# Products turned in 32x32 blocks and through memory, in place of TensorE transposes

### What is the reference?

```python
xn = layernorm(x)                                # x: 1024 tokens (8 tiles of 128) x 512
s = silu(xn @ w_gate.T)                          # 1024 x 1376
s = where(rank_of_abs(s) < k smallest, 0, s)     # k = 688 of 1376 in each row
s = (s * (xn @ w_up.T)) @ w_down.T               # 1024 x 512
y = sum over the 2 experts of 16 chosen per token (4 groups, 2 kept):
        gate * ((silu(xn @ w1 + b1) * (xn @ w2 + b2)) @ w3 + b3)      # inner size 128
z = (silu(xn @ sw1 + sb1) * (xn @ sw2 + sb2)) @ sw3 + sb3             # inner size 256
out = x + s * silu(y + z)
```

### What was edited?

The 88 TensorE transposes of `s` go. VectorE transposes each masked tile in place in 32x32 blocks (`turn_blocks`, one instruction of 128x1376 for each tile): tiles 0 to 3 in the rounds of the second threshold search, in the up stage, and 4 to 7 in the expert stage. SyncE stores the blocks to a scratch tensor in device memory, 4 DMAs for each tile with runs of 32 elements (128 bytes), and loads them back whole (`load_turned`), in runs of 128 elements, into a ring of three in the space of `s`. ScalarE and VectorE split them from there. The y tiles of the full pairs, but for the last two, are stored from GpSimd's queue, and the gather of tile j+6 is issued behind the store of y tile j. Some small steps move: a `transposed_high(0)` and `transposed_low(0)` at the start, `sum_bad(1)` from j = 6 to j = 7, and `mul_h` calls among the threshold steps.

```diff
+            def store_turned(t):
+                sp.wait_ge(S["s_turned"], t + 1)
+                rows = turned[t * I:(t + 1) * I, :]
+                for q in range(0, P, BLOCK):
+                    sp.dma_start(rows[:, q:q + BLOCK].rearrange("(c a) b -> a c b", a=BLOCK),
+                                 s[q:q + BLOCK, t, :].rearrange("p (c b) -> p c b", b=BLOCK)
+                                 ).then_inc(turned_stored[t % 4], 16)
+            def load_turned(t):
+                for done in ((t, t + 1) if t < 3 else (t,)):
+                    sp.wait_ge(turned_stored[done % 4], 64 * (done // 4 + 1))
+                if t >= 3:
+                    sp.wait_ge(S["sdT_split"], 3 * (t - 2))
+                whole = (IC - 1) * P
+                sp.dma_start(turned_back(t)[:, 0:whole].rearrange("p (k m) -> p k m", m=P),
+                             turned[t * I:t * I + whole, :].rearrange("(k p) m -> p k m", p=P)
+                             ).then_inc(turned_loaded[t % 3], 16)
+                sp.dma_start(turned_back(t)[0:I_LAST, whole:], turned[t * I + whole:(t + 1) * I, :]
+                             ).then_inc(turned_loaded[t % 3], 16)
+            for t in range(HALF):
+                store_turned(t)
             sp.wait_ge(S["up_psum"], NT * NP_)
             load_down_part(0)
             load_down_part(1)
+            LOADED_AT, STORED_AT = {9: 0, 12: 1, 14: 2}, {11: 4, 13: 5, 15: 6}
             for j in range(FULL):
...
-                    sp.wait_ge(S["y_ready"], j - 1)
-                    store_y(j - 2, j % 2)
...
+                if j in LOADED_AT:
+                    load_turned(LOADED_AT[j])
+                if j in STORED_AT:
+                    store_turned(STORED_AT[j])
...
+            load_turned(3)
+            store_turned(7)
             for t in range(NT):
...
+                if t + 4 < TURNED:
+                    load_turned(t + 4)
...
-            for j in range(FULL):
+            for j in range(6):
                 gather_tokens(j)
+            for j in range(FULL - 2):
+                pool.wait_ge(S["y_ready"], j + 1)
+                pool.dma_start(slot_y[j * P:(j + 1) * P, :], y_sb[:, j % 2, :]).then_inc(full_y_stored[j % 2], 16)
+                if j + 6 < FULL:
+                    gather_tokens(j + 6)
...
+            def turn_blocks(t):
+                dve.wait_ge(S["s_masked"], t + 1)
+                dve.wait_ge(S["su_ready"], (t + 1) * NP_)
+                V.transpose(s[:, t, :], s[:, t, :]).then_inc(S["s_turned"], 1)
...
             for n in range(ROUNDS):
...
                 narrow(1, n)
+                if n < HALF:
+                    turn_blocks(n)
...
             for j in range(5 + HALF, FULL):
                 mul_h(j, j % 2)
                 for k in LOW_AFTER[j]:
                     low_down(k)
+                if HALF <= j - 5 < TURNED:
+                    turn_blocks(j - 5)
...
-                        ins = TE.transpose(bank[q][0:b - a, (k % 4) * P:(k % 4 + 1) * P], s[:, t, a:b], ident[:])
-                    ins.then_inc(S["sdT_psum"], 1)
-
-            pe.wait_ge(S["hT_ready"], n_extra * 2 + (FULL - 1))
-            transpose_products(0)
...
             for t in range(NT):
-                if t + 1 < NT:
-                    transpose_products(t + 1)
```

More of the change, by code:

```diff
@@ L64, in gated_block_kernel @@
     WARM = 14
+    BLOCK = 32
+    TURNED = 8
     WINDOW = 7
@@ L82, in gated_block_kernel @@
         slot_token_dram = nc.dram_tensor("slot_token_dram", [SLOTS, 1], I32).ap()
+        turned = nc.dram_tensor("turned", [TURNED * I, P], F32).ap()
         slot_y = nc.dram_tensor("slot_y", [SLOTS, H], F32).ap()
@@ L126, in gated_block_kernel @@
         x_early = s[:].rearrange("p t n -> p (t n)")[:, 0:HALF * H].rearrange("p (t h) -> p t h", t=HALF)
+        turned_back = lambda t: s[:].rearrange("p t n -> p (t n)")[:, t % 3 * IC * P:(t % 3 + 1) * IC * P]
         x_tiles = lambda a, b: x_early[:, a:b, :] if b <= HALF else x_late[:, a - HALF:b - HALF, :]
@@ L240, in gated_block_kernel @@
             w12_loaded0 w12_loaded1 w12_loaded2 w12_loaded3 w3_loaded0 w3_loaded1 w3_loaded2 w3_loaded3 xg_loaded0 xg_loaded1 xg_loaded2 xg_loaded3 xgT_psum xgT_ready
-            h_psum sil_ready hT_ready y_psum y_ready y_stored0 y_stored1 all_y_stored y_zero y_zeroed w12_free
-            up_psum su_ready sdT_psum sdT_high_ready sdT_split down_psum z_psum yk_loaded0 yk_loaded1 bk_loaded0 bk_loaded1
+            h_psum sil_ready hT_ready y_psum y_ready y_stored0 y_stored1 full_y_stored0 full_y_stored1 all_y_stored y_zero y_zeroed w12_free
+            up_psum su_ready s_turned turned_stored0 turned_stored1 turned_stored2 turned_stored3
+            turned_loaded0 turned_loaded1 turned_loaded2 sdT_high_ready sdT_split down_psum z_psum yk_loaded0 yk_loaded1 bk_loaded0 bk_loaded1
             x_again0 x_again1 mix_ready g_ready o_ready out_stored0 out_stored1 dve_step""".split()
@@ L249, in gated_block_kernel @@
         xg_loaded = [S[f"xg_loaded{n}"] for n in range(4)]
-        y_stored, x_again = pair_of("y_stored"), pair_of("x_again")
+        y_stored, x_again, full_y_stored = (pair_of(n) for n in ("y_stored", "x_again", "full_y_stored"))
+        turned_stored, turned_loaded = [S[f"turned_stored{n}"] for n in range(4)], [S[f"turned_loaded{n}"] for n in range(3)]
         thr_ready, act_counted = pair_of("thr_ready"), pair_of("act_counted")
@@ L265, in gated_block_kernel, with product_rows @@
         DOWN_BANKS, Z_BANKS = (3, 6), (7, 4)
+        def product_rows(t, q):
+            first, n = 4 * q * P, (min(4 * q + 4, IC) - 4 * q) * P
+            return turned_back(t)[:, first:first + n] if t < TURNED else bank[q][:, 0:n]
         LAST_BANKS = (6, 5)
@@ L391, in _ @@
                     load_down_part(3)
+                if j in LOADED_AT:
+                    load_turned(LOADED_AT[j])
+                if j in STORED_AT:
+                    store_turned(STORED_AT[j])
+            for b in range(2):
+                sp.wait_ge(full_y_stored[b], (FULL_PAIRS - 1) * 16)
+                sp.sem_inc(y_stored[b], (FULL_PAIRS - 1) * 16)
             with sp.If(n_extra > 0):
@@ L572, in _ @@
             for k in range(HC):
+                if k == 2:
+                    transposed_high(0)
                 nc.scalar.activation(proj(w_high)[:, k, I + E - LAST_COLS:], wg_last[:, k, :], ACT.Copy
                                      ).then_inc(S["w_high_ready"], 1)
-            for t in range(HALF):
+            for t in range(1, HALF):
                 transposed_high(t)
@@ L650, in copy_y @@
                 if stored is not None:
-                    act.wait_ge(y_stored[b], stored)
+                    act.wait_ge((full_y_stored if isinstance(j, int) else y_stored)[b], stored)
                 nc.scalar.activation(y_sb[:, b, :], bank[4 + b][:], ACT.Copy).then_inc(S["y_ready"], 1)
@@ L687, in product_high @@
             def product_high(t):
+                if t < TURNED:
+                    act.wait_ge(turned_loaded[t % 3], 32 * (t // 3 + 1))
+                if t >= 2:
+                    act.wait_ge(S["down_psum"], t - 1)
                 for q in range(3):
[L689 to L694, removed]
+                    cols = slice(4 * q * P, min(4 * q + 4, IC) * P)
+                    if t >= TURNED:
+                        act.wait_ge(S["sdT_psum"], 3 * (t - TURNED) + q + 1)
+                    nc.scalar.activation(sdT_high[:, t % 2, cols], product_rows(t, q), ACT.Copy
+                                         ).then_inc(S["sdT_high_ready"], 1)
             product_high(0)
@@ L772, in _ @@
             last_low(1)
+            transposed_low(0)
             last_low(2)
-            transposed_low(0)
             last_low(3)
@@ L1069, in _ @@
             dve.wait_ge(S["tile_b12_ready"], 1)
-            largest_counted(1, 0, lambda: mul_h(0, 0))
-            mul_h(1, 1)
+            mul_h(0, 0)
+            largest_counted(1, 0, lambda: mul_h(1, 1))
             largest_counted(1, 1, lambda: mul_h(2, 0))
             largest_counted(1, 2, lambda: mul_h(3, 1))
-            largest_counted(1, 3, lambda: mul_h(4, 0))
-            mul_h(5, 1)
+            mul_h(4, 0)
+            largest_counted(1, 3, lambda: mul_h(5, 1))
             exact_threshold(1)
@@ L1079, in _ @@
             general_search(1)
+            mul_h(7, 1)
             for i in range(HALF):
                 apply_mask(1, i)
-                if i % 2 == 0:
-                    mul_h(7 + i // 2, (1 + i // 2) % 2)
+                if i == 1:
+                    mul_h(8, 0)
             def low_down(k):
@@ L1107, in product_low @@
                     cols = slice(4 * q * P, (4 * q + n) * P)
-                    V.tensor_tensor(sdT_low[:, t % 2, cols], bank[q][:, 0:n * P],
+                    V.tensor_tensor(sdT_low[:, t % 2, cols], product_rows(t, q),
                                     sdT_high[:, t % 2, cols].bitcast(F32), ALU.subtract).then_inc(S["sdT_split"], 1)
@@ L1304, in _ @@
```

(2 more changed lines are left out.)

### Where does the old version spend its time?

How to read it: one execution, slowest core, us unless ns; L and a number is a source line. 1 busy time by engine, 2 the same in 40 slices (tenths; PEclk the granted TensorE clock), 3 DMA queues, 4 the chain that set the end, 5 groups by cost and what they waited for, 6 DMA issues and landing times.

```text
span 297.1 us, 4328 instructions
## 1 busy us (share of the span) xinstructions
PE 287.0 (97%) x1529; PEld 242.7 (82%) x1529; DVE 219.4 (74%) x469; ACT 135.9 (46%) x221; POOL 79.4 (27%) x81
## 2 busy tenths in 40 slices
PE   6599999999999999999999998999999999999995
PEld 6499887888788888888889887888888888888895
DVE  4985188899979998877776987833776876855862
ACT  1477464589395000676676544766822221121200
POOL 3009100078600302000020532300535554253100
PEclk9999999999999999999999999999999999999999
DMA  7929990000550125123012979942475766645511
GB/s 246 342 84 298 376 387 4 0 1 3 163 220 0 37 71 215 70 89 125 0 24 75 355 221 372 389 156 107 126 228 161 210 202 183 203 116 149 161 38 35
DMA packets 21816, 46.36 MB, mean 156 GB/s; under 512 B 2832, under 2 KB 4672, under 8 KB 21792
## 3 DMA queue, kind: packets, MB, share of 16 engines
q1 hardware_dynamic: 17376, 33.43, 31.4%
q0 software_dynamic: 4416, 12.63, 15.4%
HBM read 33.44 MB, written 12.61 MB: 155 GB/s over the span
## 4 chain that ended last, share of the span: by engine, by line
PE 89%; DMA 5%; DVE 3%; ACT 1%; issue 0%; SPq 0%; DVEq 0%; ACTq 0%
PE bank L1172 25%; PE bank L1174 24%; PE bank L1173 24%; PE bank L1281 7%; PE bank L1290 4%; PE bank L1329 3%; DMA slot_y<-y_sb 3%; DMA s<-gate_last 2%; PE bank L1253 2%; DVE top L933 1%; DVE w_low L735 0%; PE bank L1182 0%; DVE xnT_low L729 0%; ACT y_sb L652 0%; SPq L289 0%
## 5 line engine op out<-in xcount | busy, mean ns | idle before, releaser
L1172 PE MATMUL bank<-w_high,xnT_high 128*128 128x512 f32 (+2 forms) x192 | 71.8, 374 | 1.0 <-DVE xnT_low L729 0.8
L1174 PE MATMUL bank<-w_high,xnT_low 128*128 128x512 f32 (+2 forms) x192 | 71.5, 372 | 0.0
L1173 PE MATMUL bank<-w_low,xnT_high 128*128 128x512 f32 (+2 forms) x192 | 71.5, 372 | 0.0
L1172 PEld LDWEIGHTS bank<-w_high,xnT_high 128*128 128x128 f32 x192 | 36.0, 188 | 7.1 <-DVE xnT_low L729 1.4
L552 ACT ACTIVATE act_junk<-mag_rows,cur 128x1376 bf16<-128x1376 f32 x25 | 36.1, 1442 | 12.4 <-DVE cur L925 6.6
L1173 PEld LDWEIGHTS bank<-w_low,xnT_high 128*128 128x128 f32 x192 | 36.1, 188 | 5.7
L1174 PEld LDWEIGHTS bank<-w_high,xnT_low 128*128 128x128 f32 x192 | 36.0, 188 | 5.5
L1172 PE MATMUL bank<-w_high,sdT_high 128*128 128x512 f32 (+3 forms) x99 | 36.9, 373 | 0.0
L1174 PE MATMUL bank<-w_high,sdT_low 128*128 128x512 f32 (+3 forms) x99 | 36.6, 370 | 0.0
L1173 PE MATMUL bank<-w_low,sdT_high 128*128 128x512 f32 (+3 forms) x99 | 36.5, 368 | 0.0
L709 ACT ACTIVATE mix_g<-mix_g 128x512 f32<-128x512 f32 x8 | 5.1, 633 | 48.6 <-DVE mix_g L1125 48.6
(11 more groups left out here) (200 smaller groups left out, 516.1 us busy)
## 6 DMA issues: line engine op xcount, KB each, us to landing
slot_y<-y_sb SPq DMA_DIRECT2D x1, 4096.0 KB, 17.6
slot_y<-y_sb SPq DMA_DIRECT2D x16, 256.0 KB, 5.0
s<-w_gate_t SPq DMA_DIRECT2D x2, 1024.0 KB, 12.7
xn_rows<-mag_rows SPq DMA_DIRECT2D x1, 2048.0 KB, 9.0
w_raw<-w_up_t SPq DMA_DIRECT2D x2, 1024.0 KB, 6.5
w<-expert_w SPq DMA_DIRECT2D x4, 512.0 KB, 4.4
w<-expert_w SPq DMA_DIRECT2D x8, 256.0 KB, 5.1
w_more<-expert_w SPq DMA_DIRECT2D x4, 512.0 KB, 5.2
```

The lines of the kernel that those rows point to most:

```text
L1172: TE.matmul(dst, stat_high, mov_high, start=first, stop=False)
L1173: TE.matmul(dst, stat_high, mov_low, start=False, stop=False)
L1174: return TE.matmul(dst, stat_low, mov_high, start=False, stop=last)
```

### What were the times without the change?

| | |
|---|---|
| median of 3 runs | 298.4 us (297.88 to 299.42) |
| the profiled execution | 298.98 us, span 297.1 us |
| PE (TensorE matmul) | 287.0 us busy, 97% |
| DVE (VectorE) | 219.4 us busy, 74% |
| ACT (ScalarE) | 135.9 us busy, 46% |
| POOL (GpSimd) | 79.4 us busy, 27% |
| granted TensorE clock | 0.998 of full speed, mean |
| DMA queue of SyncE, q1 | 17376 packets, 33.43 MB, 31.4% of 16 engines |
| DMA queue of GpSimd, q0 | 4416 packets, 12.63 MB, 15.4% of 16 engines |
| packets under 512 B | 2832 of 21816 |

### What was expected?

The prediction took TensorE to bound the kernel in all three stages touched. From 298.4 us it took 9.6 us of transposes and added 2.5 us of charges, giving 291.3 us; it predicted 291 us, range 288 to 300.

### What happened to the run time?

Change in run time: +3.1%.

The kernel after takes 308.85 us (median of 5 runs, 306.28 to 310.04) beside 298.4 us of the kernel before: ratio 1.0313, 95% interval 1.0275 to 1.0351, so slower. The profiled execution took 306.65 us, with a span of 304.6 us. Medians here are of all runs of a kernel and ratios of its fast runs alone (those not over 1.5% above its fastest), so a gain told as a difference of medians can differ from the one by the ratios by about 1 us.

The account below looks back on a forecast made before the run.

Parts of the forecast that it names:

- The gain on TensorE: Transposes of the products: eight tiles at 1.20 us each leave TensorE, a ceiling of 9.6 us, or about 289 us.
- VectorE's part: Eight block transposes, 1.65 us each; first four (6.6 us) fall into VectorE's 6.1 us waits, others beside down weights' low parts.
- The charge for transfers: 1.5 us for late transfers in the expert stage and first mixes, and 1 us at the seam into the down stage.
- the seam into the down stage: Start of down stage: two tiles' transposes no longer cover the last expert product and first split; 1 us charged.
- strong case against itself: Tiles 0 to 3's stores, at 15 us or more per tile, delay expert and down weights on SyncE's queue; about 304 us.
- later gathers: GpSimd's queue: with y's stores moved there, a gather is issued later and could make TensorE wait now and then; unpriced.

### Why was the prediction wrong?

**The main cause.** The kernel got slower, 308.85 us from 298.4 us, because the turned tiles' way through device memory fills the DMA engines and SyncE's queue in the expert stage and at the start of the down stage, where TensorE depends on other transfers. With the loads and stores of the turned tiles left out, and all else of the change kept, the kernel took 289.42 us, 19.4 us less than with them (its products are then of blocks that were never put in place, which changes no instruction's size). About half of those 19.4 us, 9.0 us, is the gain that the removed transposes bring and that the transfers took back; the other 10.4 us are the slowdown.

**The gain on TensorE: right.** The prediction took eight tiles' transposes off TensorE at 1.20 us each, 9.6 us, as the ceiling. Without the transfers the ratio to the kernel before was 0.9674 (0.962 to 0.9729), or 9.8 us.

**VectorE's part: right.** Each block transpose was taken as 1.65 us, a pass over 128x1376, and took 1.608 us. Of the four in the search rounds, 4.7 us went into VectorE's waits for ScalarE, which fell from 6.1 to 1.4 us. Without the transfers TensorE waited 1.9 us for VectorE in all, and 3.9 us in the kernel before.

The Trainium skill, "VectorE: DVE Perf Modes", section "The three transpose paths", says of VectorE's transpose that it does 32x32 blocks only. The kernel's four stores of block rows for each tile show what that asks for: the blocks still have to be put in place.

**The charge for transfers: the step that failed.** The sum charged 1.5 us for late transfers and 1 us for the seam into the down stage. Measured were 19.4 us. The prediction priced a tile's transfer only by whether it is over before the next stage, and looked for room in the DMA share of single windows: 0.01 in 145 to 155 us and 0.30 in 195 to 205 us. The added transfers took 54.7 us of all 16 engines, and those shares rose to 0.70 and 0.95. At the seam, from 215 to 225 us, the kernel before already had 0.74, and the kernel after has 1.02.

The prediction's strong case against itself was that the first four tiles' stores take 15 us or more each and make the weights of the experts and of the down stage late, for about 304 us. The direction came true, but by another route. Those stores were all issued by 162.03 us, the load of the down weights behind them began at 162.08 us (161.21 us in the kernel before), and TensorE waited for no weights. Three other things were late.

**First, the issuing engine was held.** SyncE was held 4.4 to 11.1 us in issuing the four stores of one tile late in the expert stage and in the down stage, where a single one took 0.30 us at the least. Behind them, in program order, stood the increment that lets ScalarE copy the last two y tiles; it came at 224.80 us, and in the kernel before these copies began at 212.14 us. TensorE waited 5.9 us for what follows from them. With the stores of tiles 5 and 6 moved behind the last y stores, and those of tiles 6 and 7 spread over the down stage, the kernel took 301.97 us, 6.9 us less, and that wait was gone.

**Second, the gathers of tokens.** The prediction said that later gathers could make TensorE wait now and then, and gave it no price of its own. With each gather issued behind a y store, TensorE waited 5.1 us for them. With the gather put ahead of the store it waited for none, and the kernel took 303.5 us, 5.4 us less. The same late order put alone into the kernel before took 298.82 us, ratio 0.9997, and with the transfers left out of the kernel after TensorE waited 0.5 us for gathers: the order costs only beside the turned tiles' transfers.

**Third, the first gathers of y.** Beside the turned tiles' transfers one landed 7.58 us after its issue, and 9.05 us with both orders above changed together; without the transfers none took more than 5.9 us. TensorE waited 1.6 and 2.4 us for the first mix, which needs them. GpSimd issues four gathers of biases ahead of them, which wait for SyncE too; what that adds was not measured apart. With both orders changed the kernel took 300.15 us, equal to the kernel before within the noise (ratio 0.9968 to 1.0057): order was 8.7 us of the loss, and 10.7 us stayed until the transfers themselves were gone.

**Waits cost more than their length.** In 225 to 235 us the mean granted clock was 0.66. After the idle 5.86 us TensorE's matmuls of the shared expert started 0.42 us apart, the level of 1.2 GHz, and from 234.62 us on about 0.23 us apart, that of 2.4 GHz: the eight steps from 231.04 to 234.62 us took 3.58 us, and eight of 0.23 us are 1.8 us, so 1.7 us more. From 175 to 185 us, behind a wait of 2.68 us, the clock was 0.83. In all TensorE was busy 3.5 us longer than with the transfers left out, for the same number of matmuls. The Trainium skill, "TensorE: Matmul & The Clock Gate", Part 1, puts an idle array at 1.2 GHz. The trace agrees: the slow steps come right behind the idle 5.86 us.

**The short runs were over a third of it.** With the turned tiles stored in rows of 5504 bytes in place of 128, the same bytes in the same order took 301.24 us, 7.6 us less of the 19.4, and 20 us less of the DMA engines. The Trainium skill, "DMA: Bandwidth & Descriptors", section "Why small descriptors are slow (HBM only)", names a fixed cost for each small descriptor; the 20 us agree in their direction.

**What stays open.** The parts (6.9, 5.4 and 7.6 us) overlap, so their sum isn't the loss, and each is uncertain by about 1 us, as the runs of one kernel with turned tiles spread over 2.7 to 7.3 us. Stores and loads were not taken away apart, nor tiles 0 to 3 and tiles 4 to 7, so the share of each in the 10.7 us isn't known.

### What carries over to other kernels?

Work that leaves the bounding engine for the DMA engines has to be priced in DMA time of the stage where it lands, and in the slack of every other transfer there, not only by its own deadline. Ask what stands behind a DMA issue in the program of the issuing engine: an increment or a store that others need should come first. A move that is harmless alone can cost beside another: the gather order cost nothing in the kernel before, and 5.1 us of waits once the queues were full. A stretch with room says nothing of the next one: read the DMA share of every stretch in which the added transfers can run.

### What did the runs show of the hardware?

- The issue of one store on SyncE took 0.30 us at the least and 6.07 us at the most; the longest stood in a stretch (235 to 245 us) with a DMA share of 1.04. These are the durations (ns min/median/max) of the stores of turned blocks in the kernel after:

```profile
L387 SPq DMA_DIRECT2D turned<-s x32: 302/1081/6065, 136.6 to 245.0; - x32
```

  and with rows of 5504 bytes:

```profile
L388 SPq DMA_DIRECT2D turned<-s x32: 302/424/1690, 136.5 to 226.7; - x32
```

- 44032 runs of 128 bytes held the 16 DMA engines for about 20 us more than the same bytes in 5504-byte rows. By these two traces that is an estimate of some 7 ns of one engine for each run (20 us x 16 / 44032), beside other traffic.
